# A gated cross-attention block with a mixture of experts on one core: weighing from PSUM, a new way to the first scores, and 19 products that nothing reads

## What was changed

Four things are changed. (1) The way to the first scores: the second constant part of pair 0 is set by one memset of 128 partitions, those of pairs 1 and 2 go to GpSimd; VectorE instead of GpSimd normalises pair 0 and cuts its last parts; all pairs are laid out in `stack` in the same row order; the loads of pair 3 and of mask 2 are issued before the loop; the weights have a semaphore of their own. (2) The silu of a tile is written to the PSUM bank that held z1, and `weigh` reads it there, so the bank is free only after `weigh`. (3) TensorE runs 19 products of bfloat16 ones, 128 x 512, into a probability bank, which nothing reads: 6 ahead of the first mask product and 7 between it and the first scores, then 2, 2 and 2 in the rest of that step. (4) The last chunk's result is copied, transposed, added and stored in four pieces, transposed into four banks. Besides, GpSimd negates the mean in an instruction of its own and normalises with an addition.

```diff
+        last_bank = [value_bank[:, :], z1_bank[0], z3_bank[0], z1_bank[1]]
+        busy = sb("busy", [P, CHUNK], BF16)
...
         def act_of(n):
-            return act_last[:] if n % TILES == TILES - 1 else act[:, n % Z_RING]
+            return act_last[:] if n % TILES == TILES - 1 else z1_bank[n % Z_RING]
...
+        def normalise1(eng, k):
+            eng.wait_ge(s_rstd1, k + 1)
+            need(eng, s_xn_t, k)
+            for i in range(2):
+                eng.tensor_scalar(xn[:, i, :], xin[:, k % XIN_RING, i, 0:D], nmean1[:, i:i + 1], rstd1[:, i:i + 1],
+                                  ALU.add, ALU.mult).then_inc(s_xn, 1)
+        def pad_k(eng, n, done):
+            eng.memset(stack[:, n, 1].rearrange("p h t -> p (h t)").bitcast(F32), BF16_ONES).then_inc(done, 1)
... sync
             load_x(2)
+            load_x(3)
+            load_mask(2)
... gpsimd
                 pool.tensor_scalar(var1[:], mv1[:, k % 2, :, 1], EPS, None, ALU.add).then_inc(s_var1, 1)
-                pool.wait_ge(s_var1, k + 1)
+                pool.tensor_scalar(nmean1[:], mv1[:, k % 2, :, 0], -1.0, None, ALU.mult).then_inc(s_var1, 1)
+                pool.wait_ge(s_var1, 2 * k + 2)
...
-                    normalise1(j + 4)
+                    if j + 4:
+                        normalise1(pool, j + 4)
+                if j == FIRST_STEP + 1:
+                    pad_k(pool, 1, s_pad_k)
+                    pad_k(pool, 2, s_pad_k)
... scalar, silu
-                need(act_e, s_hid, n - Z_RING + 1)
+                if n % TILES == TILES - 1:
+                    need(act_e, s_hid, n - TILES + 1)
... vector
+            def first_parts(w):
+                rest_qk(0, w)
+                dve.wait_ge(s_rest1, 2 - w)
+                dve.tensor_copy(qk_parts[:, 0, 1 + 3 * w], qk_rest[:, w]).then_inc(s_part1, 1)
+                dve.wait_ge(s_part1, 2 - w)
+                dve.tensor_tensor(qk_parts[:, 0, 2 + w], qk_rest[:, w], qk_parts[:, 0, 1 + 3 * w],
+                                  ALU.subtract).then_inc(s_parts, 1)
+            dve.memset(busy[:], 1.0).then_inc(s_busy, 1)
+            pad_k(dve, 0, s_pad_first)
...
                 if j == FIRST_STEP:
+                    normalise1(dve, 0)
+                if j == FIRST_STEP + 1:
                     dve.wait_ge(s_first, N_FIRST)
+                    first_parts(1)
+                    add_of_mask(0)
+                    first_parts(0)
...
-            finish(CHUNKS - 1)
+            for t in range(CHUNK // P):
+                dve.wait_ge(s_y_t, CHUNKS + t)
+                x1_t = x1[:, B - CHUNK // P + t, :]
+                dve.tensor_tensor(x1_t, last_bank[t][:, 0:D], x1_t, ALU.add).then_inc(s_result, 1)
... tensor, layer1
-                for w, o, done, read in ((1, z3_bank[k], s_z3, s_z3_sb), (0, z1_bank[k], s_z1, s_z)):
+                for w, o, done, read in ((1, z3_bank[k], s_z3, s_z3_sb), (0, z1_bank[k], s_z1, s_hid)):
                     need(pe, read, n - Z_RING + 1)
...
+            def keep_busy(n):
+                for k in range(n):
+                    pe.matmul(prob_banks[:, k % 2, :], busy[:, 0:P], busy[:], start=True, stop=True,
+                              skip_group_check=True)
...
                 if j == -1:
                     pe.wait_ge(s_ident, 1)
-                quarter(2 * j + 2, 2 * j, 0)
+                    keep_busy(6)
+                    mask_scores(0, 0)
+                    keep_busy(7)
+                    scores(0, 0)
+                else:
+                    quarter(2 * j + 2, 2 * j, 0)
...
+                if j == -1:
+                    keep_busy(2)
                 quarter(2 * j + 2, 2 * j, 1)
...
```

More of the change, by code:

```diff
@@ L108, in build @@
         rstd1 = sb("rstd1", [P, 2])
+        nmean1 = sb("nmean1", [P, 2])
         xn = sb("xn", [P, 2, D])
@@ L125, in build @@
         rstd2 = sb("rstd2", [P, 2])
+        nmean2 = sb("nmean2", [P, 2])
         xn2 = sb("xn2", [P, 2, D])
@@ L149, in build @@
         hid = xin[:].rearrange("p k i c -> p k (i c)")
-        act = sb("act", [P, Z_RING, CHUNK])
         act_last = sb("act_last", [P, CHUNK])
@@ L154, in build @@
         y_t = sb("y_t", [P, CHUNK])
+        s_w = sem("s_w")
         s_first = sem("s_first")
@@ L159, in build @@
         s_half = sem("s_half")
+        s_busy = sem("s_busy")
+        s_pad_first = sem("s_pad_first")
         s_pad_k = sem("s_pad_k")
@@ L244, in build @@
         s_out = sem("s_out")
-        N_FIRST, N_CONST = 16 * 3, 16 * 4
+        N_FIRST, N_CONST = 16 * 2, 16 * 4
         FIRST_STEP, LAST_STEP = -4, PAIRS - 1
@@ L304, in products @@
             src = scratch[k % 2, 0:2 * apart_qk].rearrange("(w r) x -> r w x", w=2)[0:n * DK, :, heads]
[L305 to L310, removed]
+            row = 64 * g + {3: 0, 2: 1, 1: 1 + 4 * DK}[n]
+            rows_n = slice(row, row + 2 * n * DK - 1, 2)
             return stack[rows_n, k % STACK_RING, :, half].rearrange("r w h t -> r w (h t)"), src
         def fill_first(eng, g):
-            eng.wait_ge(s_pad_k, 2)
+            eng.wait_ge(s_pad_first, 1)
             eng.wait_ge(s_scratch[0], stored(0))
@@ L353, in fill_stack @@
                 if k < STACK_RING:
-                    sp.wait_ge(s_pad_k, 2 * k + 2)
+                    sp.wait_ge(s_pad_k, k)
                 sp.wait_ge(s_scratch[k % 2], stored(k))
@@ L399, in _ @@
                     swap_mask(j + 3)
-                if j < -1 and 3 <= j + 5 < PAIRS:
-                    load_x(j + 5)
-                if 2 <= j + 5 < PAIRS:
+                if 3 <= j + 5 < PAIRS:
                     load_mask(j + 5)
@@ L438, in _ @@
                         store_result(c - 1)
-            store_result(CHUNKS - 1)
-            sp.wait_ge(s_out, 16 * CHUNKS)
+            for t in range(CHUNK // P):
+                b = B - CHUNK // P + t
+                sp.wait_ge(s_result, CHUNKS + t)
+                sp.dma_start(out[b * P:(b + 1) * P, :], x1[:, b, :]).then_inc(s_out, 16)
+            sp.wait_ge(s_out, 16 * (CHUNKS - 1 + CHUNK // P))
         @block.gpsimd
@@ L464, in cut_qk2 @@
             def cut_qk2(k):
[L465 to L473, removed]
+                pool.wait_ge(s_part1, k + 2)
+                pool.tensor_tensor(qk_parts[:, k % 2, 2:4], qk_rest[:], qk_parts[:, k % 2, 1:5:3], ALU.subtract)\
+                    .then_inc(s_parts, 1)
             def scale2(k):
@@ L478, in scale2 @@
                 pool.tensor_scalar(var2[:], mv2[:, k % 2, :, 1], EPS, None, ALU.add).then_inc(s_var2, 1)
-                pool.wait_ge(s_var2, k + 1)
+                pool.tensor_scalar(nmean2[:], mv2[:, k % 2, :, 0], -1.0, None, ALU.mult).then_inc(s_var2, 1)
+                pool.wait_ge(s_var2, 2 * k + 2)
                 pool.tensor_tensor(rstd2[:], var2[:], half[:], ALU.pow).then_inc(s_rstd2, 1)
@@ L485, in normalise2 @@
                 for i in range(2):
-                    pool.tensor_scalar(xn2[:, i, :], x1[:, 2 * k + i, :], mv2[:, k % 2, i, 0:1], rstd2[:, i:i + 1],
-                                       ALU.subtract, ALU.mult).then_inc(s_xn2, 1)
+                    pool.tensor_scalar(xn2[:, i, :], x1[:, 2 * k + i, :], nmean2[:, i:i + 1], rstd2[:, i:i + 1],
+                                       ALU.add, ALU.mult).then_inc(s_xn2, 1)
             def cut_x(k):
@@ L533, in _ @@
                     scale1(j + 4)
-                    normalise1(j + 4)
+                    if j + 4:
[3 more added lines that the diff above has]
+                    pad_k(pool, 2, s_pad_k)
                 if batch_exists(2 * j + 2):
                     fill_max_rows(2 * j + 2)
-                if pair_exists(j + 3):
+                if pair_exists(j + 3) and j + 3:
                     cut_qk2(j + 3)
@@ L546, in _ @@
                     bias_x(2)
+                    pool.memset(last_rows[:], 1.0).then_inc(s_ones, 1)
+                    pool.memset(act_last[:], 0.0).then_inc(s_rest, 1)
                 if j == LAST_STEP:
@@ L582, in copy_xn_t, with cut_qk0 @@
                 act_e.activation(xn_t[:], in_bank[:, 0:2 * P], ACT.Copy).then_inc(s_xn_t_sb, 1)
-            def cut_qk0(k):
+            def cut_qk0(k, ws=(1, 0)):
                 need(act_e, s_scratch[k % 2], stored(k - 2) if k >= 2 else 0)
-                for w in (1, 0):
+                for w in ws:
                     act_e.wait_ge(s_qk, 2 * k + 2 - w if k == 0 else 2 * k + 2)
@@ L654, in copy_weights @@
                 act_e.dma_start(routing[:, c * CHUNK:(c + 1) * CHUNK], weight_t[:]).then_inc(s_weight_dram, 16)
-            for dst, src in (w_sb, wqkvo), (ident_sb, ident), (cols_sb, cols):
+            act_e.dma_start(w_sb[:], wqkvo).then_inc(s_w, 16)
+            for dst, src in (cols_sb, cols), (ident_sb, ident):
                 act_e.dma_start(dst[:], src).then_inc(s_first, 16)
@@ L686, in _ @@
                 if j == FIRST_STEP + 1:
+                    cut_qk0(0, (1,))
                     copy_xn_t(0)
-                    cut_qk0(0)
+                    cut_qk0(0, (0,))
```

(38 more changed lines are left out.)

## What the kernel has to compute

```python
def flamingo(x, ctx, mask, g_xattn, g_ffn, ...):        # x, ctx: 16 x 128 x 128, fp32
    x = x + tanh(g_xattn) * attention(layernorm(x), ctx, ctx, mask)   # 16 heads of 8
    x = x + tanh(g_ffn) * experts(layernorm(x))
    return x

def experts(x):                                          # x: 2048 tokens x 128
    scores = softmax(x @ gate_w.T)                       # 8 experts
    idx = top_k(scores + gate_b, 2)
    rw = scores at idx, 0 elsewhere
    h = silu((x @ w1 + b1) * (x @ w3 + b3))              # 176 wide, each expert
    y = sum_e rw[e] * (h[e] @ w2[e] + b2[e])
    return y + silu((x @ sw1 + sb1) * (x @ sw3 + sb3)) @ sw2 + sb2
```

## Where the time went without the edit

| | before |
|---|---|
| median of three runs | 261.19 us |
| profiled execution: its own time / its span | 257.1 / 255.3 us |
| granted TensorE clock, mean | 0.978 |
| busy: PE (matmul) / PEld (weight load) | 218.4 / 153.5 us |
| busy: DVE (VectorE) / ACT (ScalarE) / POOL (GpSimd) | 199.6 / 166.8 / 171.8 us |
| first product of scores (L1106) / first product of the experts (L1226) | 21.85 / 117.45 us |
| last layer-2 product starts / final y copy, transposes, addition | 249.23 / 0.70, 1.13, 0.69 us |

### Its profile

The page is one execution under the profiler, slowest core; times in us unless marked ns, Lnnn a source line. Parts: engine busy times, 40 slices in busy tenths (PEclk is TensorE's granted clock), DMA queues, the critical chain, the costliest instruction groups (busy, mean ns, idle before and its releaser), DMA issues.

```text
span 255.3 us, 5814 instructions
## 1 busy us (share of the span) xinstructions
PE 218.4 (86%) x2024; PEld 153.5 (60%) x2024; DVE 199.6 (78%) x388; ACT 166.8 (65%) x317; POOL 171.8 (67%) x193
## 2 busy tenths in 40 slices
PE   0554789999999989699987999899899999999962
PEld 0232445665676656366765778676688876888631
DVE  6364857898897979973599968799988899889861
ACT  2220137776677757369786879886898877887841
POOL 5983856779999676458459797544577755775730
PEclk9999999999999999989999999999999999999985
DMA  7169666767655463202524332132372543164101
GB/s 218 55 165 267 171 194 180 228 188 215 187 149 148 140 188 84 55 2 64 111 72 113 91 108 79 44 88 94 116 153 70 140 155 103 46 145 142 43 1 42
DMA packets 28663, 30.98 MB, mean 121 GB/s; under 512 B 4345, under 2 KB 20985, under 8 KB 28633
## 3 DMA queue, kind: packets, MB, share of 16 engines
q1 hardware_dynamic: 26848, 29.60, 41.9%
q10 hardware_dynamic: 760, 0.79, 1.2%
q0 software_dynamic: 1024, 0.21, 0.5%
HBM read 25.07 MB, written 4.26 MB: 115 GB/s over the span
## 4 chain that ended last, share of the span: by engine, by line
PE 39%; POOL 25%; DVE 14%; issue 12%; DMA 4%; SPq 2%; POOLq 1%; ACT 1%; DVEq 0%
POOL hid_lo L557 11%; DVE neg_max L825 4%; PE bank L1294 3%; POOL xn L455 3%; PE bank L1288 3%; DVE xin L1004 3%; PE bank L1289 3%; DMA stack<-max_t 2%; PE bank L1142 2%; PE score_banks L1082 2%; POOL stack L504 2%; PE score_banks L1106 2%; DMA xin<-xc 2%; PE score_banks L1228 2%; PE score_banks L1227 2%
## 5 line engine op out<-in xcount | busy, mean ns | idle before, releaser
L557 POOL TENSOR_TENSOR hid_lo<-xin,hid_hi 128x512 fp32r<-128x512 f32 x50 | 71.5, 1436 | 37.2 <-ACT hid_hi L741 34.6
L1004 DVE SCALAR_TENSOR_TENSOR xin<-act,ecols_sb,weight_rows 128x512 f32<-128x512 f32 x44 | 51.1, 1162 | 7.7 <-POOL hid_lo L557 6.5
L825 DVE TENSOR_REDUCE neg_max<-score_banks 128x8 f32<-128x1024 f32 x32 | 39.1, 1220 | 10.4 <-PE score_banks L1106 10.0
L741 ACT ACTIVATE hid_hi<-xin 128x512 fp32r<-128x512 f32 x52 | 32.6, 627 | 15.7 <-DVE xin L1004 14.1
L610 ACT ACTIVATE probs<-prob_banks 128x1024 f32<-128x1024 f32 x32 | 32.5, 1014 | 12.8 <-PE prob_banks L1119 12.8
L504 POOL DMA_DIRECT2D stack<-max_t x32 | 19.9, 623 | 19.5 <-ACT max_t L603 19.1
L736 ACT ACTIVATE act<-stack 128x512 f32<-128x512 f32 x48 | 30.1, 627 | 2.8 <-DVE stack L931 2.5
L1294 PE MATMUL bank<-hid_lo,we_hi 128*128 128x512 f32 x52 | 22.6, 435 | 4.5 <-POOL hid_lo L557 4.0
L1288 PE MATMUL bank<-hid_hi,we_hi 128*128 128x512 f32 x52 | 21.7, 417 | 0.8 <-ACT hid_hi L741 0.7
L1289 PE MATMUL bank<-hid_hi,we_lo 128*128 128x512 f32 x52 | 20.6, 395 | 0.0
L1082 PE MATMUL score_banks<-mask_add,ident_bf 64*64 64x512 bf16 x64 | 14.3, 440 | 6.5 <-DVE neg_max L825 5.1
(11 more groups left out here) (151 smaller groups left out, 579.1 us busy)
## 6 DMA issues: line engine op xcount, KB each, us to landing
weight_rows<-routing_scratch SPq DMA_DIRECT2D x16, 256.0 KB, 3.3
parts_scratch<-qk_parts SPq DMA_DIRECT2D x7, 384.0 KB, 3.2
stack<-parts_scratch SPq DMA_DIRECT2D x14, 192.0 KB
we_in<-experts SPq DMA_DIRECT2D x7, 312.0 KB, 4.1
xin<-xc SPq DMA_DIRECT2D x8, 256.0 KB, 4.2
mask_in<-mk SPq DMA_DIRECT2D x8, 256.0 KB, 3.3
stack<-parts_scratch SPq DMA_DIRECT2D x14, 128.0 KB
weight_rows<-routing_scratch SPq DMA_DIRECT2D x8, 224.0 KB, 3.0
```

The source lines that it names most:

```text
L557: pool.tensor_tensor(hid_lo[:, n % HID_RING], hid[:, n % HID_SLOTS], hid_hi[:, n % HID_RING], ALU.subtract).then_inc(s_hid_lo, 1)
L741: act_e.activation(hid_hi[:, n % HID_RING], hid[:, n % HID_SLOTS], ACT.Copy).then_inc(s_hid_hi, 1)
L825: dve.tensor_reduce(neg_max[:, b % 2, :, 0, G * h:G * h + G], score_banks[:, :, :].rearrange("p g (h k) -> p g h k", h=G), AX.X, ALU.max, ...
L1004: dve.scalar_tensor_tensor(hid[:, k], act_of(n), ecols_sb[:, 2, m:m + 1], rows_m, ALU.add, ALU.mult).then_inc(s_hid, 1)
```

## Forecast, written ahead of the run

Bounds: one way through all engines up to the first scores, then TensorE-VectorE exchange up to about 39 us; in the experts TensorE, VectorE close behind. Sum: 261.2 - 6 (start, unread products) - 4 (experts) - 0.8 (end) + 1.5 (GpSimd), about 252 us, range 246 to 258.5.

## On the chip

Run time went down by 5.1%.

The changed kernel takes 247.28 us in the median of four runs (245.38 to 249.16), against 260.85 us for the kernel before, run beside it (258.33 to 265.44). The ratio is 0.949, 95% interval 0.937 to 0.960: 13.6 us less. The profiled executions are closer to each other than the medians: 247.8 us with a span of 246.0, against 257.1 with 255.3. So the traces show 9.3 us of it, and what follows goes by both. Medians are over all executions, while the ratios leave out most of those in a second, slower state at a lower granted clock. The granted clock alone does not make the difference: executions at 0.977 to 0.985 took 257.1 to 259.5 us before the change and 245.4 and 246.7 us after it.

What follows compares the result with a forecast made beforehand.

Steps and rivals of the forecast that it cites:

- the term for the experts: Experts: `weigh` with one operand in PSUM saves 18 us of VectorE, counting only in ten to twelve tiles, 4 us.
- TensorE lets little of it through: Experts: TensorE, busy 37.97 of 40 us, lets VectorE's saving count only where VectorE sets the pace, 4 us.
- The rival that was named: Attention pipeline swallows the start's gain; held z1 bank costs 0.15 us times 52; about 263 us; no separate chance given.
- The unread products: Attention: they fill TensorE's waiting and bring its higher level some 15 us earlier; 2.5 us minus 0.5 for themselves.
- six shorter quarters: Attention: six quarters at TensorE's higher level, about 0.4 us less each, 2.5 us.
- The way to the first scores and the early loads: Start: memsets 1 us, normalisations about 1, last part 0.3, pair 3's load 1 to 2; with unread products 5.5 to 6.
- The loads of pair 3 and of a mask: Start: pair 3's load, 4.83 us in the chain, is issued long before it is wanted, giving 1 to 2 us.
- the two normalisations: Start: they leave GpSimd, where they take 1.59 us, which gives about 1 us.
- Cutting the last part on VectorE gives 0.3: Way to the first scores: cutting the last part on VectorE gives 0.3 us.
- GpSimd's added instructions: Attention: sixteen more short instructions in GpSimd's chain cost perhaps 1.5 us.
- The end, 0.8 us: End of the kernel: handling the last result in pieces gives 0.8 us.

## Review

### Why the prediction was right in its outcome, and where its steps missed

It gave 252 us, 246 to 258.5, and 0.68 for faster by over 2%; measured were 247.28 us and a ratio of 0.949. The direction held, and the time lies in the range, 4.7 us below the number. Its largest miss is the term for the experts, 4 us where the runs give 7 to 10; most of the 4.7 us are that.

**The main cause of the 13.6 us is weigh read from PSUM.** `weigh` is VectorE's multiplication of a tile's silu by the token weights. Moved to PSUM alone, on the kernel before, it brings 8.0 us (261.03 to 253.01; 7.1 by the ratios), and taken out of the changed kernel it costs 10.1 (247.28 to 257.37; 9.1 by the ratios). In the traces the stretch from the first to the last high part of the experts takes 111.9 and 112.7 us with it, 117.8 and 119.0 without.

The mechanism is a hold between VectorE and GpSimd. With two large operands in SBUF, 26 of 48 `weigh` took 1.11 to 1.79 us, the others 0.73 to 0.76. In each of the 26, a GpSimd subtraction of two SBUF operands was under way when `weigh` began (25 times the low part of a tile, once that of x), and `weigh` took what was left of it plus 0.54 to 0.56 us. In none of the other 22 was such a subtraction under way. One of the 26, in the trace of before:

```profile
166.60 1.31 POOL L557 TENSOR_TENSOR hid_lo<-xin,hid_hi 128x512 fp32r<-128x512 f32 x1 [1.29 <-ACT hid_hi L741]
167.34 1.12 DVE L1004 SCALAR_TENSOR_TENSOR xin<-act,ecols_sb,weight_rows 128x512 f32<-128x512 f32 x1
```

After the change the same overlap costs nothing. Eleven `weigh` of the changed kernel began with 0.58 to 1.18 us of such a subtraction left and took 0.73 to 0.75 us, as here:

```profile
138.72 1.31 POOL L571 TENSOR_TENSOR hid_lo<-xin,hid_hi 128x512 fp32r<-128x512 f32 x1 [1.45 <-ACT hid_hi L758]
138.85 0.74 DVE L1023 SCALAR_TENSOR_TENSOR xin<-score_banks,ecols_sb,weight_rows 128x512 f32<-128x512 f32 x1
```

The one long case left (1.65 us with 1.10 left) is a tile whose silu is still in SBUF. The hold goes the other way too: a subtraction that began 0.15 to 0.16 us after a `weigh` in SBUF took up to 1.75 us instead of 1.30. The Trainium skill, in "SBUF — State Buffer", section "SBUF: two separate sides", says that VectorE and GpSimd share a pair of ports under an exclusive lock, which a VectorE instruction with two SBUF inputs contends for against a GpSimd instruction that reads SBUF, and that the later of the two fully blocks. The trace agrees in who is held, and a full wait fits the times: the 0.55 us on top are the same whether 0.57 or 1.24 us of the subtraction were left. One `weigh` began with 0.51 us of a GpSimd normalisation left, which reads SBUF too, and took 0.74 us; what made the difference there is open.

**The mis-sized term: "TensorE lets little of it through", 4 us for the experts.** The prediction took TensorE's 37.97 us busy out of 40 as a floor, and let the gain count only in the ten to twelve tiles with the routing among them. It was none: in the same forty microseconds the changed kernel runs 186 products instead of 177. In the trace of before, products recorded as 0.39 us long start 0.23 us after each other (166.66, 166.89 and 167.12 us), so the busy time of matmuls overlaps their pipeline and hides gaps; it is no measure of how fast they start. The size that was needed is tiles per time: 117.8 us for 51 tiles, 2.31 us each, against nine products at 0.23 us, 2.07. That left 0.24 us a tile, 12 us, as an estimate, for VectorE to give back; 5 to 6.5 of them came. Nor was it the routing alone: the first 13 tiles, where most of it lies, got 2.2 us shorter (34.2 to 32.1), the next 13 1.6, the next 13 1.0 and the last 12 0.5. Beyond the tiles, the last products run at 2.4 GHz instead of 1.2 where `weigh` is from PSUM (see the end, below), 1.3 us with the change alone; 5.9 and 1.3 are 7.2 us, next to the 7.1 by the ratios.

**The rival that was named: the start's gain is swallowed and TensorE waits for a z1 bank held until `weigh`, 0.15 us in each of 52 tiles, 263 us in all.** It did not come about. That wait exists, but it is rare: TensorE's multiplication waited for `weigh` three times, 1.7 us in all, and its weight loads six times, 4.3 us. Against that, the waits for GpSimd's low part fell from 4.0 us (8 times) to 0.6 (once), and those of the weight loads from 9.3 us (14) to 1.5 (2).

**The unread products, 2 us net, brought nothing that shows.** Without the 19 products the kernel takes 247.18 us, with them 247.28. It was right that they raise TensorE to its 2.4 GHz level earlier (two mask products in 0.40 instead of 0.64 us at 30 us), and the 7th maximum comes 1.7 us earlier (36.1 instead of 37.8); two maxima later the difference is 0.06 us. The step that failed was to count six shorter quarters (a quarter is the mask and score products of half the heads of a batch) as time of the whole: the next scores wait for a pair's parts to be stored and loaded again, 4.56 and 3.37 us in the chain.

**The way to the first scores and the early loads: 5.5 to 6 us with the products, of which the way and the loads were to be 3.3 to 4.3; measured 5.7.** With the old way, the old loads and no unread products the kernel takes 252.94 us. The total was near, partly by luck: the products brought nothing and the rest 5.7. The loads of pair 3 and of a mask, issued early, brought 2.5 to 3.5 us by the medians (2.1 to 4.1 by the ratios) instead of 1 to 2; with the loads put back into the loop VectorE waits 3.59 us for x at 25.64 us, and the kernel takes 249.73 us. The way brought 2.2 to 3.2 (2.4 to 4.4 by the ratios), where 2.3 were predicted. None of these four is well clear of the noise. In the rows two of its steps are as predicted: the statistics start at 4.70 instead of 5.48 us, behind the load of x, and the two normalisations take 0.60 instead of 1.59 us. "Cutting the last part on VectorE gives 0.3" missed, since the change also moved two memsets to GpSimd, and the cast ahead of the last part is held through both (start, length):

```profile
10.91 1.84 POOL L335 MEMSET stack<- 128x1024 f32 x2
11.15 1.75 DVE L835 CAST qk_parts<-qk_rest 128x256 bf16<-128x256 f32 x1
```

The same cast took 0.29 and 0.33 us before. Whether this costs time at the end was not tried.

**GpSimd's added instructions, 1.5 us against: the wrong sign for its work.** The negated mean costs 0.24 us a pair, but the normalisation that adds it takes 0.45 us where the one that subtracted took 0.80 (0.89 instead of 1.59 for a pair), so GpSimd does about 0.4 us less a pair in each of the two normalisations. No run isolates what that is worth.

**The end, 0.8 us.** The time from the last high part to the end fell from 8.35 to 6.8 us; with the four pieces but weigh in SBUF it is 7.8, with weigh from PSUM alone, the end in one piece, 7.0. So the pieces are about 0.55 us beside SBUF and 0.25 beside PSUM, below the 0.8. The rest goes with TensorE's level. The last products before:

```profile
248.37 0.43 PE bank L1288
248.80 0.43 PE bank L1289
```

and after:

```profile
240.33 0.23 PE bank L1329
240.56 0.23 PE bank L1330
```

Before, TensorE had stood idle 0.54, 0.28, 0.72, 0.73 and 0.52 us ahead of products from 242.17 us on and ran the last ones at 1.2 GHz; after, it stood idle 0.34, 0.64 and 0.52 us and stayed at 2.4. The other traces fall the same way: the last products are at the lower level with weigh in SBUF and at the upper with weigh from PSUM alone.

**What was overlooked: the split of the routing steps.** The change also moves two steps of the routing on VectorE (the diff shown ahead leaves them out) from behind one pair's maxima to a later place. In the kernel before, a comparison of 128 x 32 elements was held there while GpSimd cut weights:

```profile
102.77 1.97 DVE L897 TENSOR_TENSOR r_pick<-r_bias,r_max 128x32 f32<-128x32 f32 x1
103.09 1.51 POOL L497 TENSOR_TENSOR we_lo<-we_in,we_hi 128x624 fp32r<-128x624 f32 x1
```

From the 28th to the 32nd maximum it was 14.1 us before and 15.4 with weigh from PSUM alone, both with the old split, and 12.1 in five of the six traces with the new one. The gain is not safe: with the old loads and the same new split another small instruction was held 2.63 us, and the stretch was 14.3 us. Alone this was not tried; the kernel that had it beside the negated mean, the pieces and weigh from PSUM, with the old start, took 252.94 us, no less than weigh from PSUM alone (253.01). The change also moves the filling of `last_rows` and `act_last`, 0.48 us each ahead of the first maximum, from VectorE to GpSimd; no run isolates it.

The sum of what was isolated is 8.0 (weigh) and 5.7 (start), 13.7 us, next to the 13.6 measured; what weigh is worth rises to 10.1 when it is the last to be added, so the parts are not independent, or the medians differ by that much. By the ratios the two are 7.1 and 6.5, together 13.6.

### What to carry to other kernels

Look at the shortest and the longest case of one instruction, not its mean: a mean of 1162 ns made of 0.74 and 1.11 to 1.79 us was a hold by another engine here, which the other engine's rows at the same time confirmed, and moving one operand to PSUM removed it. A nearly full busy share is not a floor; divide the time by the number of tiles and compare that with the spacing of back-to-back products. Gains ahead of a stage that waits for DMA must be followed from trace to trace of several kernels, since a single pair of traces showed the start's gain as lost when it was not, and two traces of one and the same attention lay 3 us apart in its middle. And a raised clock can be real in the rows and not show at the end.

### What the runs showed of the hardware

- VectorE is held even on the smallest work: a scalar_tensor_tensor of 128 x 32 elements that takes 0.19 us took 2.63. It began while GpSimd was issuing two DMAs (102.22 us, 1.22 us long) and ended 0.07 us after the second of two subtractions of 1.52 and 0.72 us behind them. A cast of 0.29 us took 1.75 beside two GpSimd memsets, which have no operand to read.

```profile
103.08 2.63 DVE L924 SCALAR_TENSOR_TENSOR r_bias<-r_sel,r_bias 128x32 f32<-128x32 f32 x1
```

```profile
103.46 1.52 POOL L505 TENSOR_TENSOR we_lo<-we_in,we_hi 128x624 fp32r<-128x624 f32 x1
104.92 0.72 POOL L500 TENSOR_TENSOR x_lo<-xn_t,x_hi 128x256 fp32r<-128x256 f32 x1
```

- GpSimd's normalisation of 128 x 128 with an addition and a multiplication took 0.45 us, with a subtraction and a multiplication 0.80. The source of the first operand's column changed with it (a mean inside the statistics, a tile of its own), so which of the two does it is open.
- The column of the granted clock shows 1.00 for the kernel before between 20 and 40 us, while its 512-column mask products follow each other in the 0.43 us of the 1.2 GHz level until 39.5 us. The spacing of the products tells the level there, the column does not. In the changed kernel the column does fall, to 0.50 between 23 and 26 us, where a pair of mask products is at the lower level too.
